# Attention scores from high and low parts, and the last turns of the pipelined norm reordered

**Profiler page.** How to read it: one execution, slowest core, us unless ns; L and a number is a source line. 1 busy time by engine, 2 the same in 40 slices (tenths; PEclk the granted TensorE clock), 3 DMA queues, 4 the chain that set the end, 5 groups by cost and what they waited for, 6 DMA issues and landing times.

```text
span 3431.7 us, 40183 instructions
## 1 busy us (share of the span) xinstructions
PE 3013.6 (88%) x16396; PEld 2283.7 (67%) x16396; DVE 1625.7 (47%) x3073; ACT 1057.4 (31%) x1478; POOL 780.4 (23%) x532
## 2 busy tenths in 40 slices
PE   3878359989999889998899998698979899999998
PEld 3776248867788677887678876453537677776644
DVE  7895036555355563545635455103042555555422
ACT  0013036542354332443415433201121333333300
POOL 4888820012244220442203431100000000000000
PEclk9999779999999999999999999799989899999999
DMA  7432289631111110111101113600112554342030
GB/s 221 73 57 25 19 205 324 219 109 34 26 32 25 38 46 26 32 25 38 46 18 32 32 27 72 167 0 0 45 33 53 124 118 110 89 95 78 15 105 30
DMA packets 127249, 245.73 MB, mean 72 GB/s; under 512 B 81768, under 2 KB 83993, under 8 KB 121340
## 3 DMA queue, kind: packets, MB, share of 16 engines
q1 hardware_dynamic: 29341, 152.36, 16.1%
q0 software_dynamic: 91648, 64.84, 9.8%
q10 hardware_dynamic: 6078, 25.97, 2.1%
HBM read 160.81 MB, written 87.59 MB: 72 GB/s over the span
## 4 chain that ended last, share of the span: by engine, by line
PE 72%; DVE 10%; POOL 7%; issue 5%; DMA 3%; ACT 2%; POOLq 0%; SPq 0%; DVEq 0%; ACTq 0%
PE banks L1451 15%; PE banks L1468 13%; PE banks L1458 7%; PE banks L1389 7%; PE banks L1530 6%; POOL cnt_odd L516 4%; PE banks L1398 4%; PE banks L1399 3%; PE banks L1400 3%; PE banks L1408 3%; POOL cnt_tab L516 3%; PE banks L1409 3%; PE banks L1410 3%; DVE arena L805 2%; DMA ct_tab<-arena 1%
## 5 line engine op out<-in xcount | busy, mean ns | idle before, releaser
L1451 PE MATMUL banks<-arena 128*125 128x500 f32 (+3 forms) x1440 | 552.2, 519 | 18.7 <-ACT arena L1244 4.4
L1468 PE MATMUL banks<-arena 125*125 125x128 f32 (+1 forms) x4800 | 558.9, 272 | 0.0
L1468 PEld LDWEIGHTS banks<-arena 125*125 125x125 f32 x4800 | 543.0, 188 | 0.0
L805 DVE CUSTOM_DVE_ANT_0 arena<-banks,arena 125x1250 f32<-125x1250 f32 x240 | 427.6, 1782 | 9.3 <-issue 9.3
L1451 PEld LDWEIGHTS banks<-arena 128*125 128x125 f32 (+1 forms) x1440 | 250.6, 187 | 256.4 <-issue 249.7
L541 POOL DMA_INDIRECT bia_tab<-arena x160 | 198.6, 1241 | 922.7 <-DVE arena L781 880.0
L1458 PE MATMUL banks<-arena 125*125 125x125 f32 x2400 | 312.2, 278 | 101.9 <-ACT arena L1248 101.6
L1244 ACT ACTIVATE arena<-banks 125x750 f32<-125x750 f32 x240 | 191.0, 796 | 651.0 <-PE banks L1458 648.2
L1458 PEld LDWEIGHTS banks<-arena 125*125 125x125 f32 x2400 | 292.5, 190 | 133.3 <-ACT arena L1248 104.8
L1248 ACT ACTIVATE arena<-arena 125x1250 f32<-125x1250 f32 x240 | 320.7, 1336 | 88.9 <-DVE arena L808 88.5
L804 DVE MEMSET arena<- 125x1 f32 x240 | 14.2, 59 | 564.1 <-PE banks L1451 494.9
(11 more groups left out here) (225 smaller groups left out, 4363.5 us busy)
## 6 DMA issues: line engine op xcount, KB each, us to landing
bia_tab<-arena POOLq DMA_DIRECT2D x9, 5000.0 KB, 68.7
arena<-bia_tab SPq DMA_DIRECT2D x9, 4375.0 KB
arena<-in_w SPq DMA_DIRECT2D x32, 1024.0 KB, 5.3
arena<-lc_tab SPq DMA_DIRECT2D x30, 546.9 KB
arena<-key_dram SPq DMA_DIRECT2D x19, 500.0 KB, 4.3
cnt_tab<-arena ACTq DMA_DIRECT2D x1, 6187.5 KB, 28.8
cnt_odd<-arena ACTq DMA_DIRECT2D x1, 6187.5 KB, 44.4
cnt_tab<-cnt_odd POOLq DMA_DIRECT2D x10, 610.4 KB, 8.9
```

The source lines that it names most:

```text
L805: v.tensor_tensor_reduce(out=pairs(PR[:, n % 2, :]), in0=halves(n % 2), in1=add, scale=1.0, scalar=-3.0e38, op0=ALU.add, op1=ALU.max, accu ...
L1451: o = pe.matmul(hv[:, a:a + w, :], q, k[:, a * 250:(a + w) * 250], start=True, stop=True)
L1468: o = pe.matmul(bank(6 + i % 2)[:, h * dh:(h + 1) * dh], PT[:, n % 2, j * P:(j + 1) * P], V[:, j, h * dh:(h + 1) * dh], start=(j == 0), st ...
```

**Timings so far.**

| what | before |
|---|---|
| median of 3 runs | 3446.47 us |
| profiled execution, its own time | 3433.51 us |
| its span in the profile | 3431.7 us |
| TensorE (PE) busy | 3013.6 us, 88% of the span |
| VectorE (DVE) busy | 1625.7 us, 47% |
| ScalarE (ACT) busy | 1057.4 us, 31% |
| score matmuls (L1451), share of the chain that ended last | 15% |
| product matmuls (L1468), share of the chain | 13% |
| transposes of probabilities (L1458), share of the chain | 7% |
| mean granted TensorE clock | 0.958 of full speed |

**Computes.**

```python
for i in range(NUM_BLOCKS):
    y = _cond_layer_norm(x, cond, s1_w[i], s1_b[i], b1_w[i], b1_b[i])
    q = (y @ wq + bq).reshape(N, H, Dh) * Dh ** (-0.5)
    k = (y @ wk + bk).reshape(N, H, Dh)
    v = (y @ wv + bv).reshape(N, H, Dh)
    scores = jnp.einsum('ehd,ehd->eh', q[src], k[dst])
    ex = jnp.exp(scores - segment_max(scores, src)[src])
    attn = ex / segment_sum(ex, src)[src]
    x = x + segment_sum(attn[:, :, None] * v[dst], src).reshape(N, D) @ wo + bo
    y = _cond_layer_norm(x, cond, s2_w[i], s2_b[i], b2_w[i], b2_b[i])
    x = x + jax.nn.relu(y @ m_w1[i] + m_b1[i]) @ m_w2[i] + m_b2[i]
```

**Modification.** Queries and keys get high parts (a copy by ScalarE) and low parts (a subtraction by VectorE). The parts of the keys and of the first 500 columns of the queries are made beside the value projection, the last columns of the keys after it; ScalarE copies the other queries before attention, and VectorE subtracts them at steps 5 and 9. The parts lie where the inputs of the projections lay, and the low part of the attention output moves to where the raw queries lay. In the pipelined norm the row tiles 2 and 3 get their parts one turn earlier, the last turn beside an update comes before the statistics of the update's last tiles, the second scales come one update earlier, and of the two weight splits in the update one comes two tiles later and one moves into the next stage. Core of the diff:

```diff
+        QUERIES = [[part(f"Q_high_{c}", aT1 + c * N, N) for c in range(KC)], T2P[0]]
+        KEYS = [[part(f"K_high_{c}", aW + 2 * KC * D + c * N, N) for c in range(KC)], T2P[1]]
+        OUT_T = [T1P[0], by_chunk(part("out_low", aT2, KC * N))]
...
 # VectorE, norm turn
-                    if in_parts and d >= 2:
+                    if in_parts and d >= 2 and (alone or d != LEAD):
                         low_T(t, d - 2)
+                    if not alone and d == LEAD - 1:
+                        low_T(t, d - 1)
...
 # VectorE, update
                     o.then_inc(S["x_upd"], 1)
+                    if turn is not None and i == NT - 1:
+                        turn(i - LEAD)
...
-                        if i in (5, 9):
-                            scales(norm_at, i // 4 - 1, *BATCHES[i // 4 - 1])
-                        if i >= 5:
-                            turn(i - 5)
+                        if i == LEAD:
+                            scales(norm_at, 0, *BATCHES[0])
+                        if LEAD <= i < NT - 1:
+                            turn(i - LEAD)
+                        if i == NT - 2:
+                            scales(norm_at, 1, *BATCHES[1])
...
 # VectorE, value projection
+                    if split_keys and i == 5:
+                        key_parts(t, 0)
+                        query_parts(t, 0)
+                    if split_keys and i == 7:
+                        key_parts(t, 1)
                     g += 1
+                if split_keys:
+                    key_parts(t, 2)
...
 # VectorE, up
+                    if j == 1:
+                        low_part(WD, t_down, 1)
...
 # VectorE, attention
+                        if n in (5, 9):
+                            query_parts(split_at, (n - 1) // 4)
...
-                update(at(f"wo.{L}"), X, split_after={4: WU, 6: WD}, norm_at=t, turn=turn)
+                update(at(f"wo.{L}"), X, split_after={6: WU}, norm_at=t, turn=turn)
...
 # ScalarE, norm turn
+                    if in_batches and d == LEAD - 1:
+                        take_T(t, d - 2, in_parts)
                     if in_batches and d in (0, 4, 8):
                         wait(act, S["rstd_ready"], t("rstd_ready"), d // 4 + 1)
...
-                    if in_parts and d >= 2:
+                    if in_batches and d == LEAD - 1:
+                        take_T(t, d - 1, in_parts)
+                    elif in_parts and d >= 2 and not (in_batches and d == LEAD):
                         take_T(t, d - 2, in_parts)
...
 # ScalarE, value projection
+                    if split_keys and i == 4:
+                        key_parts(t, 0)
+                        query_parts(t, 0)
+                    if split_keys and i == 7:
+                        key_parts(t, 1)
                     g += 1
+                if split_keys:
+                    key_parts(t, 2)
+                    for j in (1, 2):
+                        query_parts(t, j)
...
+            def key_parts(t, j):
+
+                a, n = CHUNKS[j]
+                turned_out(t, a + n)
+                for c in range(KC):
+                    act.activation(KEYS[0][c][:, a:a + n], T3[:, c, a:a + n], ACT.Copy).then_inc(S["k_hi"], 1)
...
 # TensorE, scores
+                        (qh, ql), (kh, kl) = [q[h][:, i * P:(i + 1) * P] for q in QUERIES], [k[h] for k in KEYS]
+                        hv = halves(n % 2)
+                        for a, w in ((0, 2), (2, 2), (4, 1)):
+                            cols = slice(a * 250, (a + w) * 250)
+                            pe.matmul(hv[:, a:a + w, :], qh, kh[:, cols], start=True, stop=False)
+                            pe.matmul(hv[:, a:a + w, :], qh, kl[:, cols], start=False, stop=False)
+                            o = pe.matmul(hv[:, a:a + w, :], ql, kh[:, cols], start=False, stop=True)
+                        o.then_inc(S["s_done"], 1)
+                        return
```

More of the change, by code:

```diff
@@ L234, in build @@
             x_in res_in0 res_in1 stats_ready std_ready rstd_ready xn_ready cond_ready y_ready yT_ready yT_out
-            w0_in w1_in w2_in w3_in col_in gb_in gb_used qbs_ready grp_done out_a out_d upd_done x_upd
+            q_hi k_hi q_parts k_parts w0_in w1_in w2_in w3_in col_in gb_in gb_used qbs_ready grp_done out_a out_d upd_done x_upd
             lct_in0 lct_in1 bia_first bia_in0 bia_in1 s_done max_ready negmax p_ready t_done t_out_a t_out_d pv_done o_ready oT_done oT_out
@@ L266, in build @@
             norm_stage(f"n1.{L}", "cond", in_parts=True, batches=len(BATCHES) if L else 1)
-            stage(f"qkv.{L}", w2_in=16, hi_ready=1, w_ready=1, col_in=16, cws_ready=1, qbs_ready=1, grp_done=34, out_a=17, out_d=17)
+            stage(f"qkv.{L}", w2_in=16, hi_ready=1, w_ready=1, col_in=16, cws_ready=1, qbs_ready=1, grp_done=34, out_a=17, out_d=17,
+                  k_hi=12, q_hi=12, k_parts=12, q_parts=12)
             logs = dict(lc_pre=NT, lc_log=NT, lc_ready=NT, lc_saved0=8 * NT, lc_saved1=8 * NT) if L == 0 else {}
             att_stage(f"att.{L}", 4, w3_in=16, hi_ready=1, w_ready=1, oT_hi=NT, lct_in0=16 * NT, lct_in1=16 * NT, **logs)
-            stage(f"wo.{L}", w4_in=16, w5_in=16, hi_ready=2, w_ready=2, upd_done=NT, x_upd=NT)
+            stage(f"wo.{L}", w4_in=16, w5_in=16, hi_ready=2, w_ready=1, upd_done=NT, x_upd=NT)
             norm_stage(f"n2.{L}", "cond", in_parts=True, batches=len(BATCHES))
-            more = dict(w1_in=16, hi_ready=1, w_ready=1) if L < LAYERS - 1 else {}
+            more = dict(w1_in=16, hi_ready=1, w_ready=2) if L < LAYERS - 1 else dict(w_ready=1)
             stage(f"up.{L}", cws_ready=1, grp_done=12, out_a=12, out_d=12, **more)
@@ L568, in low_T, with query_parts @@
                 b = banks[0:128, (4 if name == "yT" else 6) + i % 2, 0:500].rearrange("p (c x) -> p c x", c=KC)
-                v.tensor_tensor(T1P[1][:, :, cols], b, T1P[0][:, :, cols].bitcast(F32), ALU.subtract).then_inc(S[name + "_out"], 1)
+                high, low = T1P if name == "yT" else OUT_T
+                v.tensor_tensor(low[:, :, cols], b, high[:, :, cols].bitcast(F32), ALU.subtract).then_inc(S[name + "_out"], 1)
+            def key_parts(t, j):
+                a, n = CHUNKS[j]
+                for c in range(KC):
+                    wait(v, S["k_hi"], t("k_hi"), KC * j + c + 1)
+                    v.tensor_tensor(KEYS[1][c][:, a:a + n], T3[:, c, a:a + n], KEYS[0][c][:, a:a + n].bitcast(F32), ALU.subtract).then_inc(S["k_parts"], 1)
+            def query_parts(t, j):
+                a, n = CHUNKS[j]
+                for c in range(KC):
+                    wait(v, S["q_hi"], t("q_hi"), KC * j + c + 1)
+                    v.tensor_tensor(QUERIES[1][c][:, a:a + n], T2[:, c, a:a + n], QUERIES[0][c][:, a:a + n].bitcast(F32), ALU.subtract).then_inc(S["q_parts"], 1)
             def low_part(w, t, k):
@@ L677, in update, with qkv @@
                     statistics(norm_at, 2, *BATCHES[2])
-            def qkv(t, scale, turn, cwr_at, values=False, counts=None, merges=()):
+            def qkv(t, scale, turn, cwr_at, values=False, counts=None, merges=(), split_keys=False):
                 wait(v, S["col_in"], t("col_in"), 16)
@@ L713, in qkv, with up @@
                             log_counts(counts, i, part)
-            def up(t, turn, next_keys, merges):
+            def up(t, turn, t_down, next_keys, merges):
                 turn(LEAD)
@@ L781, in merge, with attention @@
                     v.tensor_tensor(MRG[:, 4, :], MRG[:, 1, :], MRG[:, 3, :], ALU.add).then_inc(S["mrg_ready"], 1)
-            def attention(t, heads, third, counts=False, merges=()):
+            def attention(t, heads, third, counts=False, merges=(), split_at=None):
                 steps = heads * NT
@@ L1000, in _ @@
                     turn = norm(at("n1.0"), X, "cond", in_parts=True)
-                qkv(at(f"qkv.{L}"), 128.0 ** -0.5, turn, cwr(f"qkv.{L}"), True, at(f"att.{L}") if L == 0 else None, MERGE_AT.get(f"qkv.{L}", ()))
-                attention(at(f"att.{L}"), 4, False, L == 0, MERGE_AT.get(f"att.{L}", ()))
+                qkv(at(f"qkv.{L}"), 128.0 ** -0.5, turn, cwr(f"qkv.{L}"), True, at(f"att.{L}") if L == 0 else None, MERGE_AT.get(f"qkv.{L}", ()), True)
+                attention(at(f"att.{L}"), 4, False, L == 0, MERGE_AT.get(f"att.{L}", ()), at(f"qkv.{L}"))
                 t = at(f"n2.{L}")
                 turn = norm_turns(t, "cond")
-                update(at(f"wo.{L}"), X, split_after={4: WU, 6: WD}, norm_at=t, turn=turn)
-                up(at(f"up.{L}"), turn, None if last else WK, MERGE_AT[f"up.{L}"])
+                update(at(f"wo.{L}"), X, split_after={6: WU}, norm_at=t, turn=turn)
+                up(at(f"up.{L}"), turn, at(f"wo.{L}"), None if last else WK, MERGE_AT[f"up.{L}"])
                 split(CWS[0], cwr(f"up.{L}"))
@@ L1140, in take_T, with turned_out, key_parts, query_parts @@
                 act.activation(dst[:, :, i * P:(i + 1) * P], banks[0:128, 4 + i % 2, 0:500].rearrange("p (c x) -> p c x", c=KC), ACT.Copy).then_inc(S[done], 1)
```

(32 more changed lines are left out.)

**Forecast.** The prediction took TensorE to bound the attention, its scores, transposes and products running one after the other without gaps. It summed 62 + 28 + 4 - 7 = 87 us saved, giving 3360 us, range 3338 to 3392 us.

**Outcome.** Run time went down by 2.6%.

| what | before | after |
|---|---|---|
| median | 3447.43 us (4 runs, 3446.31 to 3451.70) | 3358.95 us (4 runs, 3352.09 to 3365.18) |
| ratio, with its 95% interval | | 0.9741 (0.9720 to 0.9762) |
| profiled execution, its own time | 3433.51 us | 3359.79 us |
| its span | 3431.7 us | 3358.0 us |
| mean granted TensorE clock | 0.958 | 0.957 |

The account below looks back on a forecast made before the run.

Parts of the forecast that it names:

- Scores, forecast 62 us: Attention scores: nine products on parts replace three fp32 matmuls, saving 0.39 us a step, about 62 us over 160 steps.
- The start, 7 us back: Before the first exponential: last key chunk, eight ScalarE query copies and table load delay 2.5 us a layer, none in first.
- The first layer, forecast at the full gain: Layer one's attention: counted in the 160 steps at 0.39 us each, with no start delay because it waits for counts.
- The norm, forecast 28 and 4 us: TensorE's waits for low parts: new order saves 3.5 us at eight update ends, 28 us; moved weight split perhaps 4.
- The slower side: Scores: if narrow products' weight loads are not hidden, 1.1 us more a step, kernel about 3600 us; chance slower 0.04.

**Why the prediction came out right, term by term.**

It gave 3360 us where 3358.95 us were measured, as a sum: 62 us from the scores, 28 and 4 us from the norm, less 7 us at the start of attention. The sum is right, but by luck: in the profiled execution the scores, less their cost at the start, gave about 33 us in place of 55 us (36.2 us in the four attentions, less 3.6 us in the gaps before three of them), and the norm about 50 us in place of 32 us. That one fell short by about as much as the other went beyond is nothing that the forecast worked out.

**The main cause of the outcome** is two gains of about the same size. With three-product scores alone the kernel was 45 us faster (ratio 0.9869); with the norm's new order and the moved weight splits alone it was 52 to 56 us faster (by medians, and by the ratio 0.9838). Together they measured 88 us in one set of runs (ratio 0.9741), and in a second 92 us by the medians and 97 us by the ratio (0.9717).

**Scores, forecast 62 us.** The mechanism was right: three fp32 matmuls of 2.10 us a step became nine products that start 0.23 or 0.12 us apart, and the steady step went from 5.38 to 5.00 us as the arithmetic had it. The size was off. Between a layer's first transpose and its last product lie 38 of its 40 sets of scores, 14.4 us at 0.38 us each, and layers two to four got 12.7, 11.8 and 9.4 us. The trace says where the rest is. In each layer the first two steps gave back 1.6, 1.6 and 2.6 us (next point). One step of layer three then took 1.0 us longer than the same one of layer two, and two steps of layer four 0.6 and 1.5 us longer: there VectorE, which merges bias rows beside the steps, had waited for GpSimd's gathers and copied the transposed probabilities late. Such waits of VectorE grew from 1.7, 1.7 and 2.3 us in the three attentions to 9.5, 10.5 and 12.2 us, presumably since the faster steps reach each merge sooner. The forecast gave VectorE over 1 us of slack a step and did not look at what it waits for. No run took the merges out.

**The start, 7 us back.** ScalarE's eight copies of queries do stand before the first exponential, and the table load takes 1.28 us behind them. But the copies took 3.35 us, not the 4.4 us that were said, and part of them is hidden: before the change ScalarE waited 6.0 us there for VectorE's maximum. So the gap before attention grew by 1.2 us a layer (228.4 us with the scores alone, 227.2 us before), not by 2.5 us. A second part was not foreseen: behind the longer wait one set of scores ran at the lower clock, 3.3 us in place of 1.8 us. With the copies moved behind the first steps, that set was at the upper clock, the wait was 1.0 us shorter, and the three attentions took 5.5 us less together. So the term was near in sum, by other parts: 1.2 us in each of three gaps and 5.8 us behind them make 9 us. The Trainium skill, page "ScalarE: Activation LUTs", section "What ACT_TABLE_LOAD costs", gives about 1.28 us for the load itself, and the trace agrees.

**The first layer, forecast at the full gain.** The forecast gave this layer its full 15.6 us and did not price the transfers. In the profiled execution attention there took 217.3 us in place of 219.6 us. Each save of log counts to memory, beside the clearing of the bias table, took 20 to 22 us, the loads of counts behind the saves came 23.2 us apart, and a tile was done in 20.4 us. In a second profile of the same kernel the clears landed in 63 us, not 69 us, the loads came 21.3 to 22.0 us apart, and the layer took 207.8 us. So this is no fixed loss of the code: it comes when the loads fall behind by more than slack hides. Without the saves the layer took 206.5 us, which fits but proves little, since it is free of the stall with saves too when the clears are fast. Why the transfers were slower in the first profile stays open.

**The norm, forecast 28 and 4 us.** This is the other term that was mis-sized. The waits were forecast well: at the end of an update TensorE waited 5.8 us and now waits 1.5 us, 4.3 us where 3.5 us were said, and the waits on the condition's additions fell from 9.8 to 5.6 us, the 4 us that were said. What was left out is the clock. Each long wait let the granted clock fall, and the nine products behind it started 0.42 us apart in place of 0.23 us, 1.7 us more. Behind the short wait of 1.5 us the clock stays up. That makes 6.0 us at each of eight such ends, 48 us, and 4 us more of short waits: 52 us in place of 32 us. About 3 us of it went again, since behind another wait, of 2.4 us, some eight products of two layers now ran at the lower clock and had not before. The stages between attentions went from 227 to 214 us with the norm's order alone.

**The slower side** did not come. It was that the loads of weights would stand bare between narrow products and make the scores dearer; at 250 columns products still start 0.12 us apart while a weight load's record is 0.19 us.

**What stays open.** In the first profiled execution the third network's attention, whose code is the same, took 490.1 us in place of 474.8 us, all of it at the lower clock at its start; so the traces' spans differ by only 73.7 us. It took 474.7 us with the scores alone and 484.8 to 495.1 us in the six profiles of kernels that have the norm's new order. Whether that order has a part in it was not tried. The executions without a trace speak for chance: with the scores alone the profiled one took 3384.62 us and the others 3394.30 to 3402.82 us, at a lower mean clock, and with the norm's order alone the profiled one took 3395.06 us and one other 3378.84 us, at a higher. So differences of this size occur on both sides, but no trace shows that they lie in this stage. How much of the norm's gain comes from the earlier row tiles and how much from the moved weight splits was not separated either.

**What to carry to other kernels.**

Price a wait of the matrix engine with what comes behind it: if the granted clock falls in the wait, the rows after it show the second half of the bill, and a reordering that shortens the wait takes back both. When a stage is made faster, list every transfer that paces it by its landing time, with those that share the queues with it, and compare each with the new period and not the old one; do the same for what an engine off the critical path waits for, as VectorE for its gathers here. Work that one engine does at the start of a pipeline belongs behind the first steps if its data are needed only later.

**What the runs showed of the hardware.**

A stage can begin at half clock and stay there for tens of microseconds while TensorE is busy. The third network's attention begins behind a load, with TensorE at half clock, and in the kernel before that lasted about 10 us (windows as above):

```profile
2669.00:2679.00 10.00, 9.00 (x26) 6.05 (x27) 3.65 (x6) 2.17 (x4) 0.00 (x0) 0.50 0.89 256
2679.00:2689.00 10.00, 9.86 (x62) 7.63 (x62) 4.58 (x9) 4.34 (x6) 0.00 (x0) 0.98 0.39 54
```

In the second profile of the whole change it lasted over 40 us, with TensorE busy nearly all the time:

```profile
2573.00:2583.00 10.00, 8.84 (x25) 5.89 (x26) 3.65 (x6) 2.34 (x5) 0.00 (x0) 0.50 0.95 260
2583.00:2593.00 10.00, 10.00 (x33) 7.24 (x33) 2.28 (x6) 2.11 (x3) 0.00 (x0) 0.50 0.39 54
...
2613.00:2623.00 10.00, 10.00 (x53) 8.03 (x52) 4.55 (x7) 2.24 (x4) 0.00 (x0) 0.76 0.00 0
```

The stage took 474.8 and 492.0 us, so 17 us hang on it. With the scores alone it lasted about 10 us too, and in the six profiles with the norm's new order 33 to 55 us. The level also fell in short waits, and not always: in a wait of 2.5 us before the first transposes, and in one of 2.4 us between projections in two of four layers. Times of one kernel on one chip spread along with its mean granted clock: the kernel before ran from 3437.61 us at 0.957 to 3456.97 us at 0.949, and the whole change from 3336.32 us at 0.961 to 3350.70 us at 0.957.
